# A gated cross-attention layer with routed experts: first weights split by smaller pieces, the third group's routing one unit ahead

**Profiler page.** One profiled execution on the slowest core, in us unless ns is written; L12 is line 12 of the kernel. 1 busy time (PEld: TensorE's weight loads), 2 busy tenths in 40 slices (PEclk: granted clock), 3 DMA queues, 4 the chain that ended last, 5 costly groups with the idle time before them and its releaser, 6 DMA issues.

```text
span 483.5 us, 10602 instructions
## 1 busy us (share of the span) xinstructions
PE 461.3 (95%) x3657; PEld 394.0 (81%) x3657; DVE 310.3 (64%) x891; ACT 229.3 (47%) x859; POOL 149.4 (31%) x163
## 2 busy tenths in 40 slices
PE   6999999999999999999999999996998999999994
PEld 6577888788888888888887887875797999999994
DVE  3788876667898686899589897877562222222221
ACT  2566655555655565565555565631442223223221
POOL 3576432135413227523125332241141101101101
PEclk9999999999999999999999999999999999999998
DMA  8933878767000001000001032046998999999960
GB/s 243 297 100 114 252 249 288 248 212 232 2 2 1 1 1 46 1 1 2 1 1 46 1 126 72 2 131 187 383 312 287 356 378 365 356 331 334 344 219 19
DMA packets 62468, 79.13 MB, mean 164 GB/s; under 512 B 6154, under 2 KB 54733, under 8 KB 62416
## 3 DMA queue, kind: packets, MB, share of 16 engines
q1 hardware_dynamic: 60592, 74.19, 47.0%
q0 software_dynamic: 1728, 4.23, 2.3%
q10 hardware_dynamic: 96, 0.04, 0.0%
HBM read 55.99 MB, written 22.99 MB: 163 GB/s over the span
## 4 chain that ended last, share of the span: by engine, by line
PE 79%; DVE 8%; DMA 5%; ACT 3%; issue 2%; POOL 2%; SPq 1%; POOLq 0%; DVEq 0%
PE ps_acc L838 10%; PE ps_a L763 8%; PE ps_b L773 6%; PE ps_d L749 6%; PE ps_acc L981 6%; PE ps_s L981 6%; PE ps_b L991 6%; PE ps_c L991 6%; PE ps_c L870 5%; PE ps_s L816 5%; PE ps_b L857 3%; PE ps_c L857 3%; DMA rows_list<-stage,pos_i 2%; DMA w_sb<-in_L_ffn_W_dram 2%; PE ps_s L809 2%
## 5 line engine op out<-in xcount | busy, mean ns | idle before, releaser
L654 POOL TENSOR_TENSOR probs<-probs,recip 128x512 f32<-128x512 f32 x64 | 67.5, 1055 | 178.8 <-DVE recip L1750 178.7
L1173 ACT ACTIVATE probs<-ps_s,nmax 128x128 f32<-128x128 f32 x256 | 90.3, 365 | 59.8 <-DVE nmax L1736 59.8
L838 PE MATMUL ps_acc<-wout_split,oT 128*128 128x256 f32 x384 | 54.3, 291 | 1.2 <-DVE oT L1770 1.0
L1727 DVE TENSOR_REDUCE rowmax<-ps_s 128x4 f32<-128x512 f32 x64 | 44.0, 687 | 16.2 <-PE ps_s L816 14.0
L684 POOL DMA_INDIRECT out_dram<-y_sb,xs_sb x20 | 20.0, 1000 | 107.6 <-DVE y_sb L1815 107.3
L763 PE MATMUL ps_a<-x_split,wq_split 128*128 128x512 f32 x192 | 52.1, 407 | 0.5 <-DVE x_split L1329 0.5
L1173 ACT ACTIVATION_READ_ACCUMULATOR probs<-ps_s,nmax 128x1 f32 x256 | 52.3, 204 | 0.0
L838 PEld LDWEIGHTS ps_acc<-wout_split,oT 128*128 128x128 f32 x384 | 47.7, 190 | 5.4 <-DVE oT L1770 2.2
L1261 ACT ACTIVATE hT<-ps_acc,b_cur 128x128 f32<-128x128 f32 x80 | 22.7, 369 | 54.0 <-PE ps_acc L981 49.3
L1261 ACT ACTIVATE hT<-ps_s,b_cur 128x128 f32<-128x128 f32 x72 | 20.6, 368 | 47.4 <-PE ps_s L981 42.7
L749 PE MATMUL ps_d<-ctx_split,wk_split 128*128 128x512 f32 x160 | 41.7, 391 | 0.4 <-DVE wk_split L1360 0.4
(11 more groups left out here) (248 smaller groups left out, 788.5 us busy)
## 6 DMA issues: line engine op xcount, KB each, us to landing
w_sb<-in_L_ffn_W_dram SPq DMA_DIRECT2D x40, 1024.0 KB, 8.2
rows_list<-filling SPq DMA_DIRECT2D x8, 2210.0 KB, 9.7
xs_sb<-rows_list SPq DMA_DIRECT2D x21, 130.0 KB, 5.1
b_sb<-in_L_ffn_b_dram SPq DMA_DIRECT2D x20, 128.0 KB, 9.2
x_sb<-in_x_dram SPq DMA_DIRECT2D x4, 512.0 KB, 6.3
ctx_sb<-in_ctx_dram SPq DMA_DIRECT2D x4, 384.0 KB, 4.0
wq_raw<-in_L_xattn_Wq_dram SPq DMA_DIRECT2D x2, 512.0 KB, 6.5
wout_raw<-in_L_xattn_Wout_dram SPq DMA_DIRECT2D x1, 1024.0 KB, 10.5
```

What stands on the lines that cost most here:

```text
L654: pool.tensor_tensor(part, part, over(recip[:, half, :], 2, P), ALU.mult).then_inc(probs_ready, 1)
L838: ins = pe.matmul(ps_acc[:, b * D:(b + 1) * D], oT[:, o, b * P:(b + 1) * P], wout_split[:, w, hp, :], start=(hp == 0 and b % 2 == 0 and i ...
L1173: ins = act.activation(probs[n % 2][:, half * GT + b, :], ps_s[:, half * GP + b * P:half * GP + (b + 1) * P], ACT.Exp, bias=nmax[:, half, ...
L1727: dve.tensor_reduce(rowmax[:, half, :], ps_s[:, half * 512:(half + 1) * 512].rearrange("p (j n) -> p j n", n=P), AX_X, ALU.max).then_inc(r ...
```

**Timings so far.**

| What | Value |
|---|---|
| time, median of 3 runs | 487.71 us (484.38 to 488.95) |
| the profiled execution | 485.27 us, span 483.5 us |
| granted TensorE clock, mean | 0.996 of full speed |
| busy: TensorE, VectorE, ScalarE, GpSimd | 461.3, 310.3, 229.3, 149.4 us |
| chain that ended last | PE 79%, DVE 8%, DMA 5%, ACT 3% |
| wq_raw, 512 KB: issue to landing, median | 6.5 us |
| TensorE busy in 0 to 10, 10 to 20, 20 to 30, 30 to 40 us | 6.15, 9.09, 9.42, 10.00 us |
| TensorE busy in 320 to 330, 328 to 332, 330 to 350 us | 7.81 of 10, 1.20 of 4, 16.69 of 20 us |
| first scores (L809) start | 19.34 us |

**Task.**

```python
# x (16,128,256), context (16,128,192); 16 heads of 64, 8 experts of width 1024
def attention(x, context, g_norm, null_kv, Wq, Wkv, Wout, g_out):
    q = layer_norm(x, g_norm) @ Wq
    k, v = split(context @ Wkv)                  # heads; one null key and value are put ahead
    attn = softmax(where(mask, (q @ k.T) / 8, -max))
    return layer_norm(merge_heads(attn @ v) @ Wout, g_out)

def experts(h, Wr, W1, b1, W2, b2):
    probs = softmax(h @ Wr); e = argmax(probs)
    return max(probs) * (gelu(h @ W1[e] + b1[e]) @ W2[e] + b2[e])

x = x + tanh(g_xattn) * attention(layernorm(x), context, ...)
out = x + tanh(g_ffn) * experts(layernorm(x), ...)
```

**Modification.** At the start there are 7 dummy products instead of 16, the context is turned ahead of the small rows, and later dummies are fewer and narrower. `wk` and `wq` are split in three pieces of columns, 0 to 127, 128 to 511 and 512 to 1023, where there were two halves; unit 0 takes the first piece alone, unit 1 waits for the second. For the third group, `choose_expert` moves to unit 29, its counts have semaphores of their own and are made in unit 30, coefficients and positions follow in that unit, and half of the list's writes are issued from it. The expert numbers come in unit 31 ahead of its last denominators. Weights of tile (0,1) are asked for whole, ahead of its rows; tile (0,0)'s hidden products are cut in two, and so are the output products of tile (0,1).

```diff
...
@@ -352,7 +354,7 @@
         UNITS = NG * HP
         FIRST_SIDE = (0, 1, 2, 3, NULL_SCORES, None, NULL_OUT, None)
         SIDE = (0, 1, 2, 3, NULL_SCORES, TURN_H2, LOGITS, COUNTS)
-        LAST_SIDE = (None, None, None, None, TURN_H2, LOGITS, COUNTS, None)
+        LAST_SIDE = (None, None, None, None, TURN_H2, LOGITS, None, None)
 
         def side_of(n):
             g, hp = divmod(n, HP)
@@ -412,7 +414,9 @@
         N_ROWS, N_MASK, N_SMALL = 6, 2, 5
         HEADS_MADE, NULLS_MADE, PRODUCT_MADE, FILLING_MADE, CONSTANTS_MADE = 8, 9, 10, 19, 31
         HALF = INNER // 2
+        PIECES = (slice(0, P), slice(P, HALF), slice(HALF, INNER))
         Q_NULLS = 2
+        PIECE_AT = {0: 1, 1: 2, HP // 2: 3}
         STATS_AT = {1: 1, 4: 2, 7: 3}
         PARTS = ((0, 0), (0, 1), (1, 0))
         block = ctx.enter_context(nc.Block())
@@ -516,22 +520,21 @@
             rows(0, 0, reused=False)
             sp.wait_ge(early_ready, 1)
             sp.wait_ge(proj_k, UNITS)
-            e = expert_of(0, 1)
-            first_weights(e, 0, 1, reused=False)
+            weights(0, 1, reused=False)
             sp.wait_ge(early_ready, 2)
-            sp.wait_ge(listed, 16 * GT * (NG - 1))
             for j in range(1, NB):
-                rows(0, j, reused=False)
-            second_weights(e, 0, 1, reused=False)
+                rows(0, j, reused=False, listed_rows=16 * GT * (NG - 1))
             for j in range(2, NB):
                 weights(0, j, reused=False)
             rows(1, 0)
             weights(1, 0)
 
             sp.wait_ge(tables_ready, 1)
-            weights(1, 1)
+            e = expert_of(1, 1)
+            first_weights(e, 1, 1)
             sp.wait_ge(tables_ready, 2)
             rows(1, 1, listed_rows=16 * B)
+            second_weights(e, 1, 1)
             with sp.Fori(1, NU // NB - 1) as i:
                 for ahead, j in ((0, 2), (0, 3), (1, 0), (1, 1)):
                     rows(i + ahead, j)
...
@@ -637,13 +640,13 @@
                                              ALU.subtract, ALU.mult)
                 ins.then_inc(xn_ready, 1)
 
-            def list_rows(last):
+            def list_rows(last, first_b=0, last_b=GT):
 
                 pool.wait_ge(placed, last + 1)
                 if last == 0:
                     pool.wait_ge(filled, 16 * (E + 1))
                 pool.sem_inc(waited, 1)
-                for b in range(GT):
+                for b in range(first_b, last_b):
                     pool.indirect_dma_start(
                         out=rows_list, out_offset=bass.IndirectOffsetOnAxis(ap=pos_i[:, b:b + 1], axis=0),
                         in_=stage[:, b, :], in_offset=None).then_inc(listed, 16)
...
@@ -676,6 +679,8 @@
                     power(rstd_a, avar_ready, apow_done, g)
                 if hp == 4 and 0 < g < NG - 1:
                     power(rstd_h, hvar_ready, hpow_done, g)
+                if n == UNITS - 2:
+                    list_rows(NG - 2, 0, GT // 2)
 
             def send(i, j):
 
@@ -687,7 +692,7 @@
                     in_=y_sb[j], in_offset=None, bounds_check=B * P - 1, oob_is_err=False).then_inc(sent[j], 16)
 
 
-            list_rows(NG - 2)
+            list_rows(NG - 2, GT // 2, GT)
             power(rstd_a, avar_ready, apow_done, NG)
             send(0, 0)
             power(rstd_h, hvar_ready, hpow_done, NG)
...
@@ -754,10 +759,12 @@
                 g, hp = divmod(n, HP)
                 if hp == 0:
                     pe.wait_ge(x_split_ready, 2 * (g + 1))
-                if n == HP // 2:
-                    pe.wait_ge(wq_low, 4)
+                if n <= HP // 2 and n in PIECE_AT:
+                    pe.wait_ge(wq_low, 2 * PIECE_AT[n])
                 if n > 1:
                     pe.wait_ge(side_free, sides_before(n - 1))
+                if n == UNITS - 1:
+                    pe.wait_ge(counts_taken, 1)
                 for i, (w, t) in enumerate(PARTS):
                     for k in range(KD):
                         ins = pe.matmul(ps_a[:, :], wq_split[:, w, k, hp * P:(hp + 1) * P],
@@ -998,23 +1005,21 @@
                 turn_next(i, j)
                 outputs(i, j)
 
-            keep_busy(ident[:, :], 16)
-            pe.wait_ge(rows_in, 16 * N_ROWS)
-            pe.transpose(ps_c[:, 0:P], as_rows[:, :], ident[:, :]).then_inc(cols_ps, 1)
+            keep_busy(ident[:, :], 7)
             pe.wait_ge(c_in, 32)
             for c in range(2):
                 turn_context(first_banks[c], c).then_inc(turned, 1)
+            pe.wait_ge(rows_in, 16 * N_ROWS)
+            pe.transpose(ps_c[:, 0:P], as_rows[:, :], ident[:, :]).then_inc(cols_ps, 1)
+            keep_busy(ident[:, :], 2)
             pe.wait_ge(xn_ready, 1)
             for k in range(KD):
                 turn_x(first_banks[2 + k], k).then_inc(turned, 1)
-            x_columns = xn_cur[:, 0:2, :].rearrange("p b d -> p (b d)")
-            keep_busy(x_columns, 2)
-            pe.wait_ge(wk_low, 2)
+            keep_busy(ident[:, :], 3)
             project_k(0)
-            keep_busy(x_columns, 1)
-            pe.wait_ge(wq_low, 2)
+            keep_busy(ident[:, :], 1)
             project_q(0)
-            keep_busy(x_columns, 1)
+            keep_busy(ident[:, :], 2)
             pe.wait_ge(mask_ready, 1)
             pe.wait_ge(pool_made, HEADS_MADE)
 
@@ -1028,6 +1033,10 @@
                     add_out(n - 2)
                 if n >= 2 and (n - 1) % HP == 0:
                     add_null(n // HP - 1)
+                if n == UNITS - 2:
+                    pe.wait_ge(side_free, sides_before(n))
+                    pe.wait_ge(onehot_ready, NG - 1)
+                    router_counts().then_inc(counted, 1)
                 if n >= 1:
                     turn_probs(n - 1)
                 if n + 1 < UNITS:
@@ -1035,7 +1044,7 @@
                     project_q(n + 1)
                     project_k(n + 1)
                 if n + 1 == UNITS:
-                    hidden(0, 0)
+                    hidden(0, 0, 0, FC // 2)
                 if n >= 1:
                     weigh(n - 1)
                 tall_side(n)
@@ -1059,6 +1068,7 @@
                 if n % HP == 0 and n > 0:
                     turn_null(n // HP - 1)
 
+            hidden(0, 0, FC // 2, FC)
             turn_probs(UNITS - 1)
             add_out(UNITS - 2)
             weigh(UNITS - 1)
@@ -1070,8 +1080,9 @@
             turn_next(0, 0)
             pe.wait_ge(acc_free, NG)
             hidden(0, 1)
+            outputs(0, 1, 0, FC // 2)
             turn_next(0, 1)
-            outputs(0, 1)
+            outputs(0, 1, FC // 2, FC)
             hidden(0, 2)
             turn_next(0, 2)
             pe.wait_ge(h2_ready, NG)
...
@@ -1129,15 +1140,11 @@
 
             act.activation(warm[:, :], minus_half[:, 0:1], ACT.Exp)
 
-            def high_kv(raw, split, part, done, high):
-                cols = slice(part * HALF, (part + 1) * HALF)
-                act.wait_ge(done[part], 48)
+            def high_kv(raw, split, cols, high):
                 for c in range(2):
                     act.activation(split[:, 2 * c, cols], raw[:, c, cols], ACT.Copy).then_inc(high, 1)
 
-            def high_q(part):
-                cols = slice(part * HALF, (part + 1) * HALF)
-                act.wait_ge(wq_in[part], 16)
+            def high_q(cols):
                 for k in range(KD):
                     act.activation(wq_split[:, 0, k, cols], wq_raw[:, k, cols], ACT.Copy, scale=gn_col[:, k:k + 1]
                                    ).then_inc(wq_high, 1)
@@ -1153,13 +1160,16 @@
                 act.activation(ctx_split[:, 0, 2 * c, :], first_banks[c], ACT.Copy).then_inc(ctx_high, 1)
             act.wait_ge(cols_ps, 1)
             act.activation(as_cols[:, :], ps_c[:, 0:P], ACT.Copy).then_inc(cols_ready, 1)
-            high_kv(wk_raw, wk_split, 0, wk_in, wk_high)
+            act.wait_ge(wk_in[0], 48)
+            high_kv(wk_raw, wk_split, PIECES[0], wk_high)
             act.wait_ge(cols_ready, 1)
-            high_q(0)
+            act.wait_ge(wq_in[0], 16)
+            high_q(PIECES[0])
             for k in range(KD):
                 act.wait_ge(turned, 3 + k)
                 act.activation(x_split[:, 0, 0, k, :], first_banks[2 + k], ACT.Copy).then_inc(x_high, 1)
-            high_kv(wv_raw, wv_split, 0, wv_in, wv_high)
+            high_kv(wk_raw, wk_split, PIECES[1], wk_high)
+            high_q(PIECES[1])
 
             def take_q(n):
                 act.wait_ge(proj_q, n + 1)
@@ -1226,18 +1236,23 @@
                 act.activation(tall[:, 0:columns], bank[:, 0:columns], ACT.Copy).then_inc(tall_ready, 1)
 
             take_q(0)
+            act.wait_ge(wv_in[0], 48)
+            high_kv(wv_raw, wv_split, slice(0, HALF), wv_high)
             for n in range(UNITS):
                 exponentials(n, 0)
                 if n + 1 < UNITS:
                     take_q(n + 1)
                 exponentials(n, 1)
                 if n == 0:
-                    high_kv(wv_raw, wv_split, 1, wv_in, wv_high)
```

(75 more changed lines are left out.)

**Forecast.** It took the serial chain at the start and TensorE's waits at the end of attention as bounds: 487.7 - 2.8 - 4.5 + 0.5 = about 481 us. Predicted 481.3 us, 8 times in 10 between 477.5 and 485.8 us.

**Outcome.** The edit saved 1.3% of the run time.

The kernel after took 480.12 us (median of 4 runs, 479.18 to 481.23), the one before 486.94 us beside it (4 runs, 484.38 to 488.95). The ratio is 0.987, with a 95% interval of 0.9825 to 0.9915. The profiled execution took 479.95 us, with a span of 478.2 us against 483.5 us.

What follows compares the result with a forecast made beforehand.

Steps and rivals of the forecast that it cites:

- The start: First chain of splits and scores: first maxima 2.5 to 3 us earlier and kept, as TensorE is busy behind; 2.8 us counted.
- the end of attention: TensorE's waits around the third group's rows: about 4.5 us removed, with 0.5 us added back in the sum.
- The last scores: Unit 30, where VectorE's added routing work stands ahead of the key copy: last scores 1 to 1.5 us later.
- the lighter last unit: Last unit, with less work left in it: gives back about 1 us of the last scores' delay.
- The 4.5 us: End of attention: most of TensorE's waits for rows, their copy, tile 0's sums and weights (2.1, 0.7, 0.9, 0.9 us) removed.
- Weights asked for sooner: End of attention: weights, with positions and lists, asked for a unit sooner remove most waits, about 4.5 us together.
- a piece of 128 columns: VectorE's first splits at the start: about a quarter of the split time, some 2 us less in that chain.
- The forecast way to the other side: Unit 30 delays keys and output by 3 us, weights collide with row writes, start clock falls: ends near 489 us.

Runs made afterwards that it cites:

- the start's part alone: Kernel before with only fewer dummies, three pieces of columns and the new order of splits, third group as before: 486.5 us beside 486.8 us, ratio 0.9997.
- the third group's part alone: Kernel after with the start put back (16 dummies, splits as before), only the third group's changes kept: 481.21 us, ratio 0.9886 to the kernel before.

**Why the forecast of 481.3 us held, and which of its steps did not.**

The forecast was 481.3 us, and the kernel took 480.12 us beside 486.94 us. The main cause is the third group's routing one unit ahead: with that part alone the kernel took 481.21 us beside 486.8 us, and with the start's part alone 486.5 us. TensorE's products of tiles (0,1) and (0,2) no longer wait for rows, sums and weights; tile (0,2) began 5.15 us earlier in the profile, and the span ended 5.3 us earlier.

That the total came so near is in part luck. The start was put at 2.8 us and the end of attention at 4.0 us, 6.8 us in all, and the medians gained 6.8 us. But the start alone gave 0.3 us by the medians (0.7 us in the profile), and the third group's part alone 5.6 us.

- **The end of attention, forecast 4.5 us less 0.5 us: right in the net.** From the scores of unit 30 (0.65 us ahead) to the end (5.3 us ahead) the profile gained 4.65 us. The last scores were forecast 1 to 1.5 us later, with about 1 us given back. Against the lead that after had at unit 30 they lost 0.98 us (from 0.65 us ahead to 0.33 us behind), and the lighter last unit gave back 1.38 us. The 4.5 us were the sum of four waits for rows, their copy, sums and weights (2.1, 0.7, 0.9 and 0.9 us). Not all of it went: the wait for rows fell from 2.1 to 0.8 us and the 0.7 us for the copy stayed, but a wait of 0.4 us for weights of tile (0,1), not in the forecast, went too. The stretch from tile (0,1)'s to tile (0,2)'s hidden products was 2.83 us shorter. And the 0.9 us for tile (0,0)'s sums went with the halved output products: with the rows turned ahead of all of them that wait was back with 0.89 us.
- **Weights asked for sooner, counted among what removes the waits: for the second weights of tile (0,1) this was wrong.** With tile (0,1)'s second weights asked for behind the rows again the kernel took 480.28 us, the same, as rows that came sooner made up for a wait of 0.4 us for weights. For the first weights it was not tested. Half of the list's writes one unit ahead counts most: with all four in one go it took 485.33 us, 5.2 us more than after, 2.5 us of which in its profile is the lower clock. Rows that come sooner let the requests for the next tiles out sooner; in before the first weights of tile (0,2) were asked for at 332.02 us, in after at 328.75 us. The 2 MB asked for ahead even hold the list up, as told below.
- **The start, "first maxima 2.5 to 3 us earlier, so that stays": the step that failed.** The first scores came 2.98 us earlier, but the first exponentials only 0.78 us. The term was sized from the splits, and the next instruction in line was left out: VectorE's product for the maxima stood still until GpSimd's product over 2048 columns had ended. In before, in after and in the five experiments that kept this product whole the first exponentials began 0.05 to 0.07 us after that product's end (22.15 and 22.21 us in before, 21.37 and 21.43 in after). With a quarter of that product the instruction took 0.17 in place of 2.46 us and the kernel 478.3 us. The Trainium skill states such a rule in "SBUF — State Buffer", section "SBUF: two separate sides": VectorE with two inputs in SBUF and a GpSimd instruction that reads SBUF share a port pair, and whichever starts first holds it for its whole instruction. By that rule, the trace agrees: VectorE's reductions from PSUM ran at 0.69 us beside the same product, and of the instructions beside it in after only the one with two SBUF inputs was held. In before GpSimd's product followed VectorE's input splits and began at 17.21 us; in after it waited 2.50 us for the second half of the query weights, which were asked for no sooner (9.04 against 8.91 us), and began at 16.70 us. The first scores of the profiles with the new start and the whole product began at 15.39 to 16.36 us, the first exponentials at 20.30 to 21.43 us, each time behind that product. A smaller slip is that a piece of 128 columns was put at a quarter of the split time: the splits took 0.49 and 0.65 us in place of 1.29 and 1.41.
- **What made up for it was not forecast.** The medians gained 6.8 us and the profile 5.3 us. TensorE's clock seems to be the rest: the mean granted clock was 0.993 to 0.999 in after's four runs, and 0.983 to 0.999 in 30 runs of the kernel before, whose longer runs mostly have the lower values. The start alone had 0.979 to 0.996 in ten runs, which fits that its gain of 0.7 us in the profile does not show in its median. That shorter waits keep the clock up was seen the other way round when the list was written in one go: a wait of 2.75 us in place of 0.8 brought the clock to 0.50 of full speed from 330 to 336 us, and 2.5 us of longer products. How much of the 1.5 us this is in after, no run here isolates.

The forecast way to the other side was unit 30 delayed by 3 us, weights that collide with the row writes, and a clock that falls at the start as dummies are thinned; it did not come as a whole. Unit 30 cost about 1 us. The collision is there: the last write of the list took 6.67 us to land beside 2 MB of weights and 3.40 us beside 1 MB, though the kernel's time was the same. The clock at the start stayed at 1.00 in after's profile, but not always: with the same start and only tile (0,2)'s rows turned ahead of all output products, it was 0.60 and 0.54 of full speed from 24 to 28 us, behind an idle time of 3.36 us. So this risk is real, in one of six profiles with the new start.

**What to carry to other kernels.**

A wait in which TensorE stands idle can cost more than its length: look at what the products behind it take at the lower clock. When a chain is shortened, follow it to the next instruction of each engine and ask what else runs at that moment; a VectorE instruction that lasts ten times its usual length and ends with one of GpSimd's is a wait that no list of waits shows. For a chain of write, read back and use, bring the last write forward first, and look at what large transfers beside it do to the time it takes to land.

**What the runs showed of the hardware.**

- A VectorE instruction over 128x4 numbers, usually 0.17 us (the median of 64 in after), took 2.30 to 3.04 us beside GpSimd's 4.6 to 5.0 us product, and in the profile the time counts as busy. GpSimd filling 128x2048 numbers with zeros for 1.87 us stretched four VectorE instructions over 128x256 numbers from 1.38 to 2.95 us.
- TensorE's granted clock went from 1.00 to 0.50 around an idle time of 2.75 us with little work before and behind it. Around the idle 1.4 to 1.6 us and then 0.6 us in front of the last group's first tile it fell in three of the eight profiles and stayed up in the others, with much the same products around it. At the start it stayed up around an idle time of 2.61 to 3.06 us in four profiles and fell to 0.60 and 0.54 behind one of 3.36 us in a fifth.
- The last of the list's indirect writes took 6.67 us to land beside 2 MB of weights and 3.40 us beside 1 MB. The Trainium skill has in "DMA: Bandwidth & Descriptors", section "Queues, rings and completion order", that each DMA engine takes packets in turn from the queues that have work; a slower write beside more weights fits that, though no run here looks at single packets.
